# Layer norm of a graph convolution: the inverse root by GpSimd's power, the last tile's halves on two engines

### What is the reference?

```python
support = jnp.matmul(x, weight)            # x 4096x512, weight 512x512
output = jnp.matmul(adj, support) + bias   # adj 4096x4096
z = x + output
m = jnp.mean(z, axis=-1, keepdims=True)
v = jnp.var(z, axis=-1, keepdims=True)
return (z - m) / jnp.sqrt(v + 1e-05)       # all in float32
```

### What does the change do?

GpSimd, which has only added the bias to the residual before, now also raises the variance to the power -0.5, one column of 128 values for each tile. The variance itself is one VectorE operation per tile, two for the last. ScalarE's roots, VectorE's reciprocals and both kinds of correction leave the kernel. In the last tile VectorE normalizes the left half from SBUF and ScalarE the right half straight from PSUM, where before ScalarE copied the right half to SBUF and VectorE normalized all 512 columns. The first table load of ScalarE is asked for by a Square instead of a Sqrt. The part of the diff that holds the declarations of tiles and semaphores is left out.

```diff
...
@@ -283,7 +271,8 @@
                 elif t == 2:
                     sp.wait_ge(third_normalized, 1)
                 else:
-                    sp.wait_ge(last_normalized, 1)
+                    sp.wait_ge(left_normalized, 1)
+                    sp.wait_ge(right_normalized, 1)
                 sp.dma_start(out_tiles[:, t], normal[:, t]).then_inc(stored, DMA)
             sp.wait_ge(stored, TILES * DMA)
 
@@ -297,11 +286,16 @@
             for t in range(TILES):
                 nc.gpsimd.tensor_tensor(residual[:, t], residual[:, t], bias_all[:], ALU.add).then_inc(residual_ready, 1)
 
+            pool.wait_ge(exponent_ready, 1)
+            for t in range(TILES):
+                pool.wait_ge(variance_ready, t + 1)
+                nc.gpsimd.tensor_tensor(rstd[:, t], variance[:, t], exponent[:], ALU.pow).then_inc(rstd_ready, 1)
+
         @block.scalar
         def _(act):
 
-            act.wait_ge(eps_ready, 1)
-            nc.scalar.activation(table_warm[:], eps_quarter[:], ACT.Sqrt).then_inc(table_loaded, 1)
+            act.wait_ge(exponent_ready, 1)
+            nc.scalar.activation(table_warm[:], exponent[:], ACT.Square).then_inc(table_loaded, 1)
 
             for i, kind in enumerate(KINDS):
                 if kind == "O":
@@ -371,39 +365,25 @@
                 nc.scalar.activation(normal[:, t, columns], source, ACT.Square,
                                      accum_out=squares[:, j:j + 1]).then_inc(squares_ready, 1)
 
-            def make_root(t):
-
-                if t == LAST:
-                    act.wait_ge(left_quarter_ready, 1)
-                    act.wait_ge(squares_ready, right + 1)
-                    nc.scalar.activation(root[:, LAST], squares[:, right:right + 1], ACT.Sqrt, bias=left_quarter[:],
-                                         scale=0.25 / FEATURES).then_inc(root_ready, 1)
-                else:
-                    act.wait_ge(squares_ready, t + 1)
-                    nc.scalar.activation(root[:, t], squares[:, t:t + 1], ACT.Sqrt, bias=eps_quarter[:],
-                                         scale=0.25 / FEATURES).then_inc(root_ready, 1)
-
             def normalize(t):
 
                 act.wait_ge(rstd_ready, t + 1)
                 nc.scalar.activation(normal[:, t], y[:, t], ACT.Copy, scale=rstd[:, t]).then_inc(normalized, 1)
 
             add_squares(0)
-            make_root(0)
             add_squares(1)
-            make_root(1)
             normalize(0)
             add_squares(2)
-            make_root(2)
             normalize(1)
             add_squares(left)
             add_squares(right)
-            make_root(LAST)
-            nc.scalar.activation(y[:, LAST, HALF:FEATURES], finish[right][2], ACT.Copy).then_inc(right_copied, 1)
+            act.wait_ge(rstd_ready, TILES)
+            nc.scalar.activation(normal[:, LAST, HALF:FEATURES], finish[right][2], ACT.Copy,
+                                 scale=rstd[:, LAST]).then_inc(right_normalized, 1)
 
         @block.vector
         def _(dve):
-            nc.vector.memset(eps_quarter[:], EPS / 4).then_inc(eps_ready, 1)
+            nc.vector.memset(exponent[:], -0.5).then_inc(exponent_ready, 1)
 
             def low(destination, source, high):
 
@@ -502,68 +482,33 @@
                 nc.vector.scalar_tensor_tensor(y[:, t, columns], product, row_shift[:, t:t + 1], residual[:, t, columns],
                                                ALU.add, ALU.add).then_inc(y_ready, 1)
 
-            def make_quarter(t):
+            def make_variance(t):
 
                 dve.wait_ge(squares_ready, t + 1)
-                nc.vector.tensor_scalar(quarter[:, t], squares[:, t:t + 1], 0.25 / FEATURES, EPS / 4, ALU.mult,
-                                        ALU.add).then_inc(quarter_ready, 1)
-
-            def invert_root(t):
-                dve.wait_ge(root_ready, t + 1)
-                nc.vector.reciprocal(inverse[:, t], root[:, t]).then_inc(inverse_ready, 1)
-
-            def newton(t):
-                dve.wait_ge(quarter_ready, t + 1)
-                dve.wait_ge(inverse_ready, t + 1)
-                nc.vector.tensor_scalar(std[:, t], quarter[:, t], inverse[:, t], root[:, t], ALU.mult,
-                                        ALU.add).then_inc(std_ready, 1)
-
-            def invert_std(t):
-                dve.wait_ge(std_ready, t + 1)
-                nc.vector.reciprocal(rstd[:, t], std[:, t]).then_inc(rstd_ready, 1)
+                nc.vector.tensor_scalar(variance[:, t], squares[:, t:t + 1], 1.0 / FEATURES, EPS, ALU.mult,
+                                        ALU.add).then_inc(variance_ready, 1)
 
             add_residual(0)
-            make_quarter(0)
-            invert_root(0)
-            newton(0)
+            make_variance(0)
             add_residual(1)
-            invert_std(0)
-            make_quarter(1)
-            invert_root(1)
-            newton(1)
+            make_variance(1)
             add_residual(2)
-            invert_std(1)
-            make_quarter(2)
             add_residual(left)
-            invert_root(2)
-            newton(2)
-            invert_std(2)
+            make_variance(2)
             dve.wait_ge(squares_ready, left + 1)
-            nc.vector.tensor_scalar(left_quarter[:], squares[:, left:left + 1], 0.25 / FEATURES, EPS / 4, ALU.mult,
-                                    ALU.add).then_inc(left_quarter_ready, 1)
+            nc.vector.tensor_scalar(left_variance[:], squares[:, left:left + 1], 1.0 / FEATURES, EPS, ALU.mult,
+                                    ALU.add).then_inc(left_variance_ready, 1)
             dve.wait_ge(rstd_ready, LAST)
             nc.vector.tensor_scalar(normal[:, 2], y[:, 2], rstd[:, 2], 1.0, ALU.mult, ALU.mult).then_inc(third_normalized, 1)
 
 
-            dve.wait_ge(left_quarter_ready, 1)
+            dve.wait_ge(left_variance_ready, 1)
             dve.wait_ge(squares_ready, right + 1)
-            nc.vector.tensor_scalar(quarter[:, LAST], squares[:, right:right + 1], 0.25 / FEATURES, left_quarter[:], ALU.mult,
-                                    ALU.add).then_inc(quarter_ready, 1)
-            dve.wait_ge(quarter_ready, TILES)
-            nc.vector.reciprocal(inverse[:, LAST], quarter[:, LAST]).then_inc(inverse_ready, 1)
-            dve.wait_ge(inverse_ready, TILES)
-            dve.wait_ge(root_ready, TILES)
-            nc.vector.tensor_scalar(negative_guess[:], root[:, LAST], inverse[:, LAST], -0.5, ALU.mult,
-                                    ALU.mult).then_inc(negative_guess_ready, 1)
-            nc.vector.tensor_scalar(guess[:], root[:, LAST], inverse[:, LAST], 0.5, ALU.mult, ALU.mult).then_inc(guess_ready, 1)
-            dve.wait_ge(negative_guess_ready, 1)
-            nc.vector.tensor_scalar(correction[:], negative_guess[:], root[:, LAST], 1.5, ALU.mult,
-                                    ALU.add).then_inc(correction_ready, 1)
-            dve.wait_ge(guess_ready, 1)
-            dve.wait_ge(correction_ready, 1)
-            dve.wait_ge(right_copied, 1)
-            nc.vector.tensor_scalar(normal[:, LAST], y[:, LAST], guess[:], correction[:], ALU.mult,
-                                    ALU.mult).then_inc(last_normalized, 1)
+            nc.vector.tensor_scalar(variance[:, LAST], squares[:, right:right + 1], 1.0 / FEATURES, left_variance[:], ALU.mult,
+                                    ALU.add).then_inc(variance_ready, 1)
+            dve.wait_ge(rstd_ready, TILES)
+            nc.vector.tensor_scalar(normal[:, LAST, 0:HALF], y[:, LAST, 0:HALF], rstd[:, LAST], 1.0, ALU.mult,
+                                    ALU.mult).then_inc(left_normalized, 1)
 
         @block.tensor
         def _(pe):
```

More of the change, by code:

```diff
@@ L124, in build_program @@
         residual = sb("residual", [P, TILES, FEATURES])
[L125 to L128, removed]
+        variance = sb("variance", [P, TILES, 1])
+        exponent = sb("exponent", [P, 1])
         rstd = sb("rstd", [P, TILES, 1])
@@ L135, in build_program @@
         squares = sb("squares", [P, TILES + 1])
[L136 to L139, removed]
+        left_variance = sb("left_variance", [P, 1])
         eye_raw = sb("eye_raw", [P, P])
@@ L143, in build_program @@
         residual_lo = sb("residual_lo", [P, HALF], FP32R)
-        eps_quarter = sb("eps_quarter", [P, 1])
         table_warm = sb("table_warm", [P, 1])
@@ L165, in build_program @@
         residual_lo_ready = sem("residual_lo_ready")
-        right_copied = sem("right_copied")
-        eps_ready = sem("eps_ready")
+        exponent_ready = sem("exponent_ready")
         table_loaded = sem("table_loaded")
@@ L202, in build_program @@
         squares_ready = sem("squares_ready")
[L203 to L210, removed]
+        left_variance_ready = sem("left_variance_ready")
+        variance_ready = sem("variance_ready")
         rstd_ready = sem("rstd_ready")
@@ L213, in build_program @@
         third_normalized = sem("third_normalized")
-        last_normalized = sem("last_normalized")
```

(2 more changed lines are left out.)

### What does the profiler show before the change?

How to read it: one execution, slowest core, us unless ns; L and a number is a source line. 1 busy time by engine, 2 the same in 40 slices (tenths; PEclk the granted TensorE clock), 3 DMA queues, 4 the chain that set the end, 5 groups by cost and what they waited for, 6 DMA issues and landing times.

```text
span 108.9 us, 1639 instructions; the slowest of 8 cores (108.0 to 108.9 us)
## 1 busy us (share of the span) xinstructions
PE 101.2 (93%) x556; PEld 87.6 (80%) x556; DVE 77.1 (71%) x104; ACT 55.7 (51%) x74; POOL 5.2 (5%) x8
## 2 busy tenths in 40 slices
PE   5995999999999999999999999999999999999900
PEld 4773888888888889989988998899998888888900
DVE  0325884817999999996799911999963679854570
ACT  5220473377557638704950007999399315436640
POOL 0000000000000000000000000000000790000000
PEclk9999999999999999999999999999999999999998
DMA  2977999999999999999999920000000000000252
GB/s 42 172 249 251 409 345 302 334 349 325 355 355 340 352 328 346 328 304 361 309 328 200 299 94 0 0 0 0 0 6 0 0 0 0 0 0 0 99 192 97
DMA packets 5383, 20.34 MB, mean 187 GB/s; under 512 B 512, under 2 KB 640, under 8 KB 3840
## 3 DMA queue, kind: packets, MB, share of 16 engines
q1 hardware_dynamic: 5376, 20.25, 57.3%
HBM read 19.20 MB, written 1.05 MB: 186 GB/s over the span
## 4 chain that ended last, share of the span: by engine, by line
PE 81%; DMA 6%; DVE 4%; ACT 3%; issue 2%; SPq 1%; DVEq 0%; ACTq 0%
PE agg L574 18%; PE agg L575 18%; PE agg L576 18%; DMA raw<-operands 6%; PE acc L576 4%; PE acc L575 4%; PE acc L574 4%; PE agg L605 3%; PE agg L608 3%; PE agg L611 2%; ACT sums L371 2%; PE acc L651 2%; PE acc L646 2%; PE acc L645 2%; DVE sums L502 1%
## 5 line engine op out<-in xcount | busy, mean ns | idle before, releaser
L410 DVE TENSOR_TENSOR lo<-raw,hi 128x512 fp32r<-128x512 f32 (+3 forms) x24 | 34.8, 1465 | 11.8 <-ACT hi L318 7.1
L574 PE MATMUL agg<-hi 128*128 128x512 f32 (+1 forms) x102 | 36.5, 358 | 0.0
L575 PE MATMUL agg<-lo,hi 128*128 128x512 f32 (+1 forms) x102 | 36.5, 358 | 0.0
L576 PE MATMUL agg<-hi,lo 128*128 128x512 f32 (+1 forms) x102 | 36.5, 358 | 0.0
L318 ACT ACTIVATE hi<-raw 128x2048 fp32r<-128x2048 f32 (+1 forms) x11 | 17.6, 1604 | 14.9 <-DMA raw<-operands 8.0
L576 PEld LDWEIGHTS agg<-hi,lo 128*128 128x128 f32 x102 | 19.3, 189 | 2.9
L574 PEld LDWEIGHTS agg<-hi 128*128 128x128 f32 x102 | 19.3, 189 | 2.7
L575 PEld LDWEIGHTS agg<-lo,hi 128*128 128x128 f32 x102 | 19.3, 189 | 2.6
L316 ACT ACTIVATE hi<-raw 128x1536 fp32r<-128x1536 f32 x5 | 7.4, 1488 | 12.1 <-PE agg L576 11.0
L410 DVE TENSOR_TENSOR lo<-sums,hi 128x2048 fp32r<-128x2048 f32 x5 | 11.4, 2288 | 0.0
L576 PE MATMUL acc<-hi,lo 128*128 128x256 f32 x40 | 11.3, 283 | 0.0
(11 more groups left out here) (76 smaller groups left out, 111.2 us busy)
## 6 DMA issues: line engine op xcount, KB each, us to landing
raw<-operands SPq DMA_DIRECT2D x12, 1024.0 KB, 14.2
raw<-operands SPq DMA_DIRECT2D x8, 256.0 KB, 7.2
raw<-operands SPq DMA_DIRECT2D x4, 512.0 KB, 10.6
w_raw<-weight SPq DMA_DIRECT2D x1, 1024.0 KB, 14.1
residual<-x_rows SPq DMA_DIRECT2D x1, 1024.0 KB, 18.9
out<-sums SPq DMA_DIRECT2D x4, 256.0 KB, 2.1
bias_all<-bias SPq DMA_DIRECT2D x1, 256.0 KB, 16.9
eye_raw<-identity SPq DMA_DIRECT2D x1, 64.0 KB, 17.6
```

The source lines that it names most:

```text
L410: return nc.vector.tensor_tensor(destination, source, high.bitcast(FP32), ALU.subtract)
L574: nc.tensor.matmul(target, left_hi, right_hi, start=start, stop=False)
L575: nc.tensor.matmul(target, left_hi, right_lo, start=False, stop=False)
L576: return nc.tensor.matmul(target, left_lo, right_hi, start=False, stop=stop)
```

### How long did it take before?

| | |
|---|---|
| time, median of 3 runs | 110.08 us (109.99 to 110.23) |
| span of the profiled execution (slowest core, core 6) | 108.9 us |
| spans of the eight cores | 108.0 to 108.9 us |
| TensorE matmul, busy | 101.2 us (93%) |
| VectorE, busy | 77.1 us (71%) |
| ScalarE, busy | 55.7 us (51%) |
| GpSimd, busy | 5.2 us (5%), 8 instructions |
| mean granted TensorE clock | 0.990 to 0.997 of full speed on the cores |
| the four stores, issue to landing | 2.1 us median |

### Did it help?

The kernel now needs 0.57% less time.

The changed kernel takes 109.78 us (median of 22 runs, 109.37 at the lowest), the kernel before 110.25 us beside it (median of 22). Their ratio is 0.9943, 95% interval 0.9916 to 0.997: faster by 0.6%, which on 110.08 us is 0.63 us, with an interval of 0.33 to 0.92.

The account below looks back on a forecast made before the run. The prediction took one chain through the last tile, behind TensorE's last product, to bound the end; variance, 0.5 us power, 0.15 us handovers and ScalarE's 0.36 us half end 0.65 us before 106.40, so 109.4 us, range 108.9 to 110.3.

Parts of the forecast that it names:

- one chain behind TensorE's last product: Last tile, variance to normalization: one power and two handovers replace the 1.15 us between 104.70 and 105.85; end 0.65 sooner.
- The price of the power: GpSimd, one column: no row; estimated 0.5 us, between 0.10 (shortest operation) and 1.26 (128x512 addition); at 0.1, time 109.0.
- rival with the dear power: Power costs a whole 128x512 addition (1.26 us): last leg ends 0.1 us later, last variance pushed, about 110.5; slower 0.18.
- The handovers: Between engines in the last tile's chain: 0.15 us each, taken from the 0.13 that the first rows show.
- forecast chain: Last tile: variance 104.38 to 104.59, power 104.74 to 105.24, ScalarE's half 105.39 to 105.75.
- The three tiles ahead: Roots leave ScalarE and VectorE, but TensorE paces them; little reaches the end, right half's square not much before 103.77.
- The prediction's sum: Last tile's tail: variance starts at 104.38 instead of 104.49, normalization ends at 105.75, 0.65 us before 106.40.
- ScalarE's half of the normalization: Last tile, right half on ScalarE: as long as its square of the same data, 0.36 us, from 105.39 to 105.75.
- The split into halves: Last tile's normalization: VectorE's whole tile took 105.85 to 106.40; split, ScalarE's half takes 0.36 us.

### Why was the prediction right, and where a term was off?

The prediction said that one chain behind TensorE's last product sets the end, that a power on GpSimd shortens it, and that the tail would end 0.65 us sooner; the time was given as 109.4 us, between 108.9 and 110.3. Measured: the tail ends 0.62 us sooner, and the kernel takes 0.9943 of the time before (0.9916 to 0.997), 0.63 us less.

**The main cause** is the chain from the last tile's variance to its normalization. Before, VectorE needed 1.15 us there for a reciprocal, two guesses and a correction, each on one column of 128 values (kernel before, core 6):

```profile
104.80 0.16 DVE L553 RECIPROCAL inverse<-quarter 128x1 f32<-128x1 f32 x1
105.14 0.21 DVE L556 TENSOR_SCALAR negative_guess<-root,inverse 128x1 f32<-128x1 f32 x1 [0.17 <-DVE inverse L553]
105.27 0.20 DVE L558 TENSOR_SCALAR guess<-root,inverse 128x1 f32<-128x1 f32 x1
105.46 0.21 DVE L560 TENSOR_SCALAR correction<-negative_guess,root 128x1 f32<-128x1 f32 x1
```

Three of the four lie one behind the other and make 0.58 of the 1.15 us; the other 0.57 are handovers, the time from the end of one operation to the start of the one that waits for it (0.10, 0.18, 0.11 and 0.18). The power needs 0.79: 0.14 to reach GpSimd, 0.55 for the power and 0.10 to ScalarE. With the power and the split in the last tile alone, the tail ended 0.44 us sooner than before; with the power in the three tiles ahead alone, 0.18 us sooner. The two make up the whole 0.62. Without the split, but with all four powers, the tail ended 0.10 us later, so of the 0.44 about 0.34 belong to the power.

**The price of the power** had no row. The prediction put it between GpSimd's shortest operation (0.10 us) and its addition of 512 columns (1.26 us) and took 0.5; it is 0.55 (547 to 551 ns, four times on each of the eight cores). With the last power in two dependent steps the tail ended 0.69 us later: 0.55 and one more handover. So the whole price lies on the path, and by the same sum a power of 1.2 us would have eaten the gain. The rival with the dear power was therefore the right one to fear; its condition did not hold. The Trainium skill (GPSIMD Engine Reference, section 2.1, "Instruction dispatch") warns that the first call of freshly loaded code pays a load of about 6 us with no instruction to show for it. No run here shows such a load: the first power took no longer than the other three and started 0.14 us after its variance, as the last one did.

**The handovers** were taken as 0.15 us each, from the 0.13 us between the end of TensorE's last product and ScalarE's square in the kernel before. That gap was more than a handover: ScalarE was still busy there with the sum of the left half, which it read out until 103.87, while the square started at 103.77 (core 6):

```profile
103.68 0.19 ACT L371 ACTIVATION_READ_ACCUMULATOR sums<-sums 128x1 f32 x1
```

In the changed kernel, where ScalarE did wait for TensorE, it was 0.10. The three handovers of the forecast chain measured 0.11 from ScalarE's sum to the variance, 0.14 from VectorE to GpSimd and 0.10 from GpSimd to ScalarE (0.11 to VectorE), together 0.10 less than the 0.45 of the prediction.

**The three tiles ahead** were said to bring little to the end, as the right half's square could not start much sooner. That held for the square: it starts only 0.03 us sooner, since ScalarE now waits there for TensorE, and its sum is read out 0.02 us sooner. The other 0.15 us come from the third tile's normalization, which began at 0.73 before and begins at 0.44 now, counted from the last product's start, and no longer holds the last variance. The prediction's sum had the variance 0.11 us sooner, measured 0.17, but it did not say what would take that normalization out of the way. With the roots and corrections of the tiles ahead gone, ScalarE hands over the left half's sum 0.65 us sooner (0.14 before the last product's start instead of 0.51 behind it); with the power in the last tile alone it comes at 0.51 again, and the normalization at 0.73.

**The term that was mis-sized** is ScalarE's half of the normalization. The prediction took the square of the same data for it, 0.36 us; it takes 0.47. The square has a fixed scale, the normalization multiplies by a column of 128 values. The function is not the reason: a copy of the same half without the column, in the run that normalized the tile whole, took 0.38. The Trainium skill (ScalarE: Activation LUTs, "What ACT_TABLE_LOAD costs") gives about 93 ns for each such column operand, and the trace agrees: 0.474 against 0.366 to 0.383 us for the same 256 columns from the same tile. This 0.11 us and the power's 0.05 on the slow side, and the handovers (0.10) and the sooner sum (0.02) on the fast side, nearly cancelled: the prediction's sum had the normalization end 2.39 after the last product's start, and it ended at 2.43. So the path was right, but that its size came out within 0.04 us is in part luck, with errors against each other.

**The split into halves** was counted as a gain of 0.19 us (0.36 for 0.55). With ScalarE's true 0.47 the operation itself is hardly shorter than VectorE's 512 columns by one scalar (0.49; the 0.55 of before had two columns of scalars), yet normalizing the tile whole, behind a copy of the right half, ended 0.10 us later. Of that, 0.07 was the wait for that copy, which VectorE went through although the copy had long ended.

**The time itself**, 109.78 us, lies 0.4 above the 109.4 given. Of that, 0.17 is there because the kernel before also read higher beside it (110.25 instead of 110.08); the rest is within the spread of the runs. The tail is known to 0.02 us, the gain in time only to between 0.33 and 0.92 us.

### What carries over to other kernels?

Where a tail is a chain of operations on one column, count operations and handovers, not elements: here one 0.55 us operation on an idle engine, with two handovers, beat a path of three operations of about 0.2 us with four. Take the price of a step from a row with the same operand kinds (a column as the scale, not a constant), and count each wait on the last step, even for what is done long before. To see a few tenths of a microsecond in a kernel whose runs spread by over one, count from a fixed event near the end, here the last product.

### What did the hardware show that was not expected?

A wait for a semaphore that had been up for 0.7 us still took 0.07 us on the path, as the second of two waits in front of VectorE's normalization, when ScalarE copied the right half and VectorE normalized the whole tile. The old chain shows the same: with one wait in front, the reciprocal started 0.10 us after the variance it waited for; with a wait for a root or a copy that had been done for at least 0.3 us standing behind, the first guess and the normalization started 0.18 us after what they waited for. By these rows about 0.15 of the old chain's 1.15 us went to such waits, which is an estimate; another order of the waits was not tried.

In the changed kernel the third tile's normalization started 0.33 us after VectorE was free and its input ready, on all eight cores, for no reason that the profile shows ("issue"). The gap moved with the number of instructions that VectorE has before it. With one more memset at its start (power in the three tiles ahead alone) the gap was gone there, and stood one operation earlier: the left half's first step began 0.47 us after the end of the sum that it waits for, where in the changed kernel it is 0.10. First that run, then the changed kernel:

```profile
102.20 0.19 ACT L380 ACTIVATION_READ_ACCUMULATOR sums<-sums 128x1 f32 x1
...
102.86 0.15 DVE L521 TENSOR_SCALAR left_quarter<-squares 128x1 f32<-128x1 f32 x1 [1.08 <-ACT sums L380]
```

```profile
102.10 0.19 ACT L365 ACTIVATION_READ_ACCUMULATOR sums<-sums 128x1 f32 x1
...
102.39 0.15 DVE L499 TENSOR_SCALAR left_variance<-squares 128x1 f32<-128x1 f32 x1 [0.71 <-ACT sums L365]
```

With two more memsets (the last power in two steps) it showed in neither place. So the gap seems to go with a place in VectorE's program and not with its data; the cause stays open. It cost nothing here, since the last variance waited for ScalarE's sum either way.
